# The copy of the turned probabilities out of PSUM, moved from ScalarE to VectorE

## The diff under test

The copy of a turned block leaves ScalarE's program, where it was the last item of a step, and enters VectorE's, after the step's sums of squares and ahead of the context eviction. Its waits (`turned`, and `pv_done` for the buffer) and its signal (`pt_ready`) are the same; an activation with Copy becomes a tensor_copy.

```diff
@@ scalar engine
-            def turned_rows(m):
-                i = m % 2
-                act.wait_ge(turned, m + 1)
-                if m >= 2:
-
-                    act.wait_ge(pv_done, m - 1)
-                cols = (CHUNKS[split_tile(m)[2]] + 2) * P
-                act.activation(pt[:, i, 0:cols], T[:, 0:cols], ACT.Copy).then_inc(pt_ready, 1)
...
-                if 0 <= m - LAG_TURN < TILES:
-                    turned_rows(m - LAG_TURN)
@@ vector engine
+            def turned_rows(m):
+                i = m % 2
+                dve.wait_ge(turned, m + 1)
+                if m >= 2:
+
+                    dve.wait_ge(pv_done, m - 1)
+                cols = (CHUNKS[split_tile(m)[2]] + 2) * P
+                dve.tensor_copy(pt[:, i, 0:cols], T[:, 0:cols]).then_inc(pt_ready, 1)
...
                 for n in units_at("sum", m):
                     sum_squares(n)
+                if 0 <= m - LAG_TURN < TILES:
+                    turned_rows(m - LAG_TURN)
                 if (q := CONTEXT_AFTER.get(m - LAG_PV)) is not None:
                     context(q)
```

## The program it belongs to

```python
x = L0_attn_hidden_states                      # (4, 1024, 256), 16 heads of 128
xn = _layernorm(x, axis=-1)
...
tv, ti = jax.lax.top_k(sc, TOPK)               # sparse: 8 of the compressed entries
...
pw = e / jnp.maximum(e.sum(axis=-1, keepdims=True), 1e-09)
ctx_sparse = jnp.einsum('bhsk,bhskd->bhsd', pw, v_g)
...
pl = jax.nn.softmax(sl, axis=-1)               # local: the window of 256 keys
ctx_local = jnp.einsum('bhcqk,bhckd->bhcqd', pl, vw).reshape(Bq, NH, Sq, D)
merged = (ctx_sparse + ctx_local) * 0.5
out = merged.transpose(0, 2, 1, 3).reshape(Bq, Sq, NH * D) @ Wo + bo
...
g = _silu(_L0_ffn_ref(xn, ...))                # silu, product, Walsh-Hadamard, W2
x = x + s * g
```

## Where the time went without the edit

| | before |
|---|---|
| time, median of 3 runs | 335.6 us (335.43 to 351.25) |
| profiled execution: time / span of its slowest core | 336.0 us / 334.2 us |
| spans of the eight cores | 327.6 to 334.2 us |
| busy PE / PEld | 300.0 us (90%) / 234.5 us (70%) |
| busy DVE / ACT / POOL | 220.7 (66%) / 236.4 (71%) / 212.9 us (64%) |
| chain that ended last | PE 61%, ACT 16%, DVE 8%, POOL 7%, issue 6%, DMA 2% |
| first and last copy of a turned block | start at 83.7 and 326.8 us |

### Profiler output for the unedited kernel

The page is one execution under the profiler, slowest core; times in us unless marked ns, Lnnn a source line. Parts: engine busy times, 40 slices in busy tenths (PEclk is TensorE's granted clock), DMA queues, the critical chain, the costliest instruction groups (busy, mean ns, idle before and its releaser), DMA issues.

```text
span 334.2 us, 6674 instructions; the slowest of 8 cores (327.6 to 334.2 us)
## 1 busy us (share of the span) xinstructions
PE 300.0 (90%) x1994; PEld 234.5 (70%) x1994; DVE 220.7 (66%) x848; ACT 236.4 (71%) x674; POOL 212.9 (64%) x271
## 2 busy tenths in 40 slices
PE   8298978868999999999999996999999999899974
PEld 8287855445778787877676664687777888778753
DVE  0888545778887768587868868547777585644421
ACT  1244636499997979797987869479879496867730
POOL 4228533998997546759799999977775633602320
PEclk9789899999999999999999999799999999999999
DMA  6993251222453534126523313404231111120000
GB/s 160 345 311 149 65 192 60 43 83 66 126 97 63 34 94 33 32 66 212 144 55 68 93 31 68 125 1 51 46 66 31 34 31 34 31 49 0 20 16 16
DMA packets 41412, 27.08 MB, mean 81 GB/s; under 512 B 35456, under 2 KB 37632, under 8 KB 40864
## 3 DMA queue, kind: packets, MB, share of 16 engines
q1 hardware_dynamic: 41376, 26.66, 33.1%
HBM read 17.47 MB, written 0.52 MB: 54 GB/s over the span
## 4 chain that ended last, share of the span: by engine, by line
PE 61%; ACT 16%; DVE 8%; POOL 7%; issue 6%; DMA 2%; ACTq 0%; POOLq 0%; DVEq 0%
PE proj L1160 14%; PE context L1248 12%; PE proj L1373 8%; PE turn L1231 5%; PE proj L1352 5%; PE score L1160 5%; PE proj L1363 4%; ACT pt L722 4%; DMA wof<-x 2%; ACT prob L670 2%; ACT prob L673 2%; POOL rot L492 2%; ACT sq L618 1%; ACT rhl L663 1%; POOL rot L495 1%
## 5 line engine op out<-in xcount | busy, mean ns | idle before, releaser
L492 POOL TENSOR_TENSOR rot<-y,tabc 128x512 f32<-128x512 f32 x36 | 46.7, 1296 | 47.3 <-issue 31.8
L722 ACT ACTIVATE pt<-turn 128x512 f32<-128x512 f32 (+1 forms) x64 | 34.2, 534 | 38.7 <-PE turn L1231 38.1
L517 POOL TENSOR_SCALAR prob<-prob,rden 128x256 f32<-128x256 f32 x64 | 34.8, 547 | 34.5 <-DVE rden L943 34.5
L1248 PEld LDWEIGHTS context<-pt,cvf 128*128 128x128 f32 x192 | 29.2, 191 | 21.4 <-ACT pt L722 17.9
L881 DVE TENSOR_TENSOR rhl<-rot,rhl 128x512 f16<-128x512 f32 x33 | 31.4, 951 | 16.6 <-ACT rhl L663 16.4
L1248 PE MATMUL context<-pt,cvf 128*128 128x128 f32 x192 | 35.2, 293 | 7.5 <-ACT pt L722 6.5
L1248 PE MATMUL context<-pt,vf 128*128 128x128 f32 x256 | 39.5, 277 | 0.0
L670 ACT ACTIVATE prob<-sloc,nm,rq 128x256 f32<-128x256 f32 x64 | 37.7, 589 | 0.1
L1231 PE MATMUL turn<-cs,prob 128*128 128x128 f32 x224 | 35.4, 275 | 1.4 <-POOL prob L517 1.4
L1160 PE MATMUL proj<-wch,xnh 128*128 128x512 f16 x80 | 30.6, 382 | 5.9 <-POOL wcl L477 4.6
L1248 PEld LDWEIGHTS context<-pt,vf 128*128 128x128 f32 x256 | 34.2, 194 | 0.0
(11 more groups left out here) (147 smaller groups left out, 769.0 us busy)
## 6 DMA issues: line engine op xcount, KB each, us to landing
wst<-wqkv SPq DMA_DIRECT2D x12, 512.0 KB, 4.5
qkb_in<-qkb SPq DMA_DIRECT2D x8, 256.0 KB, 3.7
wof<-wo SPq DMA_DIRECT2D x1, 2048.0 KB, 7.6
stage<-w1t SPq DMA_DIRECT2D x1, 1024.0 KB, 15.1
stage<-w3t SPq DMA_DIRECT2D x1, 1024.0 KB, 17.2
stage<-w2t SPq DMA_DIRECT2D x1, 1024.0 KB, 6.6
wof<-x SPq DMA_DIRECT2D x1, 640.0 KB, 7.3
w2f<-tables SPq DMA_DIRECT2D x1, 528.0 KB, 13.9
```

Of the source, the lines that this page charges most:

```text
L492: pool.tensor_tensor(to, of, over_heads(tabc[:, tab, :]), ALU.mult).then_inc(rot_parts, 1)
L517: pool.tensor_scalar(prob[:, m % PB, C:W], prob[:, m % PB, C:W], rden[:, m % PB, 1:2], 1.0, ALU.mult, ALU.mult).then_inc(p_ready, 1)
L722: act.activation(pt[:, i, 0:cols], T[:, 0:cols], ACT.Copy).then_inc(pt_ready, 1)
L1248: ins = pe.matmul(X[q % 2][:, h * P:h * P + P], v, pt[:, i, cols], start=(n == 0), stop=(n == len(jobs) - 1))
```

## Measured

New time over old: 1.0207, so slower.

| | kernel before | changed kernel |
|---|---|---|
| time, median | 336.07 us (335.43 to 351.25, 4 runs) | 342.88 us (342.11 to 343.35, 4 runs) |
| profiled execution: time / span of its slowest core | 336.0 / 334.2 us | 342.11 / 340.3 us |
| busy PE / PEld | 300.0 / 234.5 us | 299.7 us (88%) / 235.4 us (69%) |
| busy DVE / ACT / POOL | 220.7 / 236.4 / 212.9 us | 253.4 (74%) / 212.7 (63%) / 214.1 us (63%) |
| granted clock, by core | 0.98 to 0.99 | 0.985 to 1.00 |

The ratio is 1.0207, 95% interval 1.0172 to 1.0242: slower by about 7 us. The execution of 351.25 us was one in a slower state of the chip, and the ratio leaves it out. The granted clock isn't the reason. At a mean clock of 0.985 the cores of the kernel before had spans of 331.9 and 331.2 us, those of the changed kernel 338.3 to 340.3 us, and the one core that had the full clock throughout still took 333.3 us.

What follows compares the result with a forecast made beforehand. TensorE was taken as the bound, held up by late copies. 4 us returned, 6.5 us of delay behind low halves and little for the maxima made net +2.5 us: predicted 338 us, range 329 to 351 us.

Steps and rivals of the forecast that it cites:

- a mechanism that did not come: Way to slower: VectorE limits the middle stages, each of 64 steps about 0.25 us longer, 351 us; chance of slower 0.33.
- What bounds it: Where the change acts, TensorE bounds the kernel, busy 29.9 of 30 us from 130 to 160 us, held up by late copies.
- 4 us returned of the 8: Context's loads and matmuls on TensorE: punctual copies could return at most 8 us; 4 us estimated to come back.
- one that the forecast named without giving it a term: ScalarE reaches later tasks earlier, so some of VectorE's 16.6 us wait for the high halves may go.
- 16 steps of 0.4 us, 6.5 us: Busy middle: copies behind a low half come later; some 16 such steps delay TensorE by 0.4 us each, 6.5 us.
- The delay of the next maxima costs little: On VectorE the added copy delays the next maxima by 0.6 us, costing little since they wait for scores anyway.
- The copy's length: Copy on VectorE, estimated from the bias addition: 684 ns for 512 columns, 0.53 us for 384, 39 us in all.
- VectorE's fill: From 160 to 190 us, about eight added copies, 5 us, bring VectorE to 28.7 of 30 us, nearly full.

## Afterwards

### Why the prediction was partly right

The forecast was 338 us, within 329 to 351, no change within 2% and leaning slower. Measured were 342.88 us, 1.0207 of the kernel before, interval 1.0172 to 1.0242: inside the range, the side it leaned to, 5 us above the likeliest time and on the edge of the 2%. That the range held is in part luck, since its upper end stood on a mechanism that did not come.

**The main cause.** The turned block's copy stands between TensorE's turn and TensorE's next context, so a late copy idles the engine that bounds the kernel. On VectorE it comes later: TensorE's idle time before the contexts grew from 7.5 to 15.0 us (medians over the cores), nearly all of the 7.7 us by which its whole idle time grew in the mean (28.9 to 36.6 us). On core 3, 6.3 of the 6.8 us of growth there are at copies that started over 0.1 us after their turn. The runs split the loss into three parts that add up by construction. Work of the copy's length put on VectorE while ScalarE still copied cost 2.7 us (339.45 us, ratio 1.008), and left the idle time before the contexts at 7.5 us. Letting the context wait for a copy in VectorE's program, with ScalarE kept as busy as before, cost another 16.7 us (355.37 us, ratio 1.0576), with 24.7 us of idle time before the contexts. Freeing ScalarE of the copy and its wait gave back 12.4 us (342.88 us, ratio 1.0207). The split depends on the order in which the parts are taken; that the middle one is the largest loss does not hang on small differences.

**Why it is later.** ScalarE had been there first at 33 of 64 tiles, starting its copy within 0.1 us of the end of the turn, and stood 38.1 us at the place of the copy, waiting for turned blocks. VectorE was there in time at 22 to 24 tiles, and stood 8.1 us. When a turn ends, it is often in the middle of a tile's maxima and marks, a bias, a low half or a sum, and it works in order. Moving the copy ahead of the sum of squares took 344.72 us, ahead of the low half too 346.1 us, so neither earlier place cures it, and shortening the sums by 14.4 us in all took 341.71 us, no difference in time that can be told. Each time some of the wait moved: to VectorE's own wait for the turned block (13.3, 16.1 and 12.4 us, from 8.1), or, with the copy moved ahead, to ScalarE, waiting for the sums. A place ahead of the maxima and marks was not tried.

**What bounds it: right.** The forecast took TensorE as the bound, held up by copies. Its matmuls were busy 300.0 us of 334.2 before and 299.7 us of 340.3 after, and the loss is its idle time. With the copy cut to 128 columns on VectorE, that idle time fell back to 29.2 us in the mean and the kernel took 334.3 us.

**"4 us returned of the 8": missed.** The forecast took 8 us as the most that punctual copies could return to TensorE, and let half of it come back because ScalarE would no longer be late. But of the 7.5 us that TensorE stood before the contexts, 4.1 us were at copies that were punctual already: only 3.4 us were there to be returned (core 3). Tile by tile, the idle time shrank at four contexts, by 1.4 us, and grew at others by 8.2 us. The 12.4 us that the freed ScalarE gave back are no such return: they count from a kernel in which VectorE's copies came later still. One way by which they came is one that the forecast named without giving it a term: VectorE's idle time ahead of the low half fell from 16.6 to 4.3 us, and with ScalarE's load kept the wait for the high halves was 11.0 us again. What share of the 12.4 us went that way is not shown.

**"16 steps of 0.4 us, 6.5 us": half of the delay, and too small.** The delay was put to copies behind a low half. On core 3 the steps with a low half ahead of the copy (directly, or with a sum of squares between them) cost 3.8 us more idle time than before, in eight tiles. After 20 of the 24 copies directly behind a low half TensorE had no idle time before the context, which mostly started 0.4 to 6.7 us after the copy's end. Another 2.9 us came in four steps without a low half, where the copy stood behind a bias and a sum of squares, 0.5 us in one behind another item, and 1.0 us in 13 tiles with punctual copies, which are longer on VectorE. The delays come to 8.2 us where the sum had 6.5. With the return of 1.4 instead of 4 us that makes 6.8 us instead of 2.5, the 6.8 us by which the median grew.

**"The delay of the next maxima costs little": right for the maxima, but another item was left out.** VectorE's wait for scores, 12.3 us, fell to 4.4 us with the load alone and to 0.6 us in the changed kernel: the slack that the argument leaned on was there, and was all spent. But the load alone cost 2.7 us, and by a path that the sum had put at nothing: the eviction of the context stands right behind the added work, and TensorE's idle time before the output projections that read it grew from 1.9 to 5.0 us (to 3.4 us in the changed kernel; means over the cores).

**The copy's length: right, and left out of the path.** The estimate of 684 ns and 0.53 us for 512 and 384 columns met 682 and 552 ns, 39.5 us in all. But ScalarE needs 586 and 482 ns for the same. Where the context waits for the copy, the difference goes straight to TensorE; the sum had no such term. On core 3 the idle time grew by 0.07 to 0.10 us at 13 contexts whose copies were punctual in both kernels, 1.0 us in all. The Trainium skill, "VectorE: DVE Perf Modes", section "Why PSUM operands drop a tier", says that an fp32 operand in PSUM holds the engine to its plain rate. The trace agrees: 130 ns for 128 more columns, about 1 ns a column. Its section "Specifications" sets ScalarE nearer to PSUM than VectorE, which goes with ScalarE's shorter copies here.

**VectorE's fill.** The forecast had 28.7 of 30 us between 160 and 190 us, the changed kernel shows 27.4. The worst case built on it, VectorE as the limit of every step at 351 us, did not come, and 14.4 us less work on VectorE without a change to the copy moved the time by no more than about 1 us. The Trainium skill, "Perfetto Trace Analysis", section "Identifying the Most-Contended Engine", ranks VectorE and ScalarE by occupancy. By that rule ScalarE, at 71% against VectorE's 66%, was the one to relieve of the two. The trace does not bear that out here: the move made them 63% and 74% and the kernel slower, and with the sums shortened, which took 14.4 us off VectorE, the time stayed what it was within the noise.

What stays open: how the 12.4 us divide between ScalarE's freed work and its freed wait, as no run kept the wait alone; how much of the 16.7 and 12.4 us is due to two side effects of the run that kept ScalarE busy, whose copies on ScalarE took 0.035 us longer and whose low halves took 1,078 ns in the mean instead of 919; and how much of the loss of the two reordered kernels is the collisions with GpSimd told of below.

### What to carry to other kernels

For a copy between two instructions of the bounding engine, ask which engine is already standing there when its input is ready, not only which one has the lower busy share: ScalarE waited 38 us for turned blocks, and started 33 of 64 copies within 0.1 us of them, VectorE 22 to 24. Price such a move in three parts, the added load, the lateness of the handed-over result, and what the freed engine gives back to others that wait for it; here they were about +3, +17 and -12 us, and the small sum hid large terms. And look behind the new work, not only at it: what stood after it, the eviction of the context, was what made the load alone cost 3 us. Shortening the handover itself, by 0.32 us a tile (20.5 us in all), was worth 8.6 us, where taking 14.4 us off the same engine elsewhere brought about 1 us.

### What the hardware showed besides

The low half, a VectorE tensor_tensor of two SBUF operands, took 0.68 to 0.69 us wherever no GpSimd instruction overlapped it, and up to 2.78 us where one did. On core 3 of the kernel with the copy ahead of the low half, one started at 160.26 us just after a GpSimd addition of 1,024 columns (160.11 to 162.47 us) and ended at 163.02, 0.55 us after it. The Trainium skill, "SBUF — State Buffer", section "SBUF: two separate sides", says that such a VectorE instruction and a GpSimd one that reads SBUF exclude each other for the whole instruction; the trace agrees. So moving an item of VectorE's by half a microsecond can cost two, where it falls under a long GpSimd instruction. The copy from PSUM kept 0.54 to 0.69 us throughout.

TensorE's clock fell on some cores after it had stood idle. On core 3 of the kernel before it stood 3.05 us waiting for a weight's low half (wcl, until 209.36 us). From 210.0 us the granted clock was 0.5, the lower of its two levels (1.2 GHz), for 3.4 us, which makes a mean of 0.66 over 5 us:

```profile
...
205.00:210.00 5.00, 1.95 (x16) 1.29 (x15) 3.66 (x17) 4.97 (x16) 5.00 (x8) 1.00 0.66 160
210.00:215.00 5.00, 5.00 (x26) 3.76 (x25) 2.60 (x5) 1.60 (x5) 4.92 (x7) 0.66 0.32 85
...
```

Core 4 of the same execution stood 2.96 us at the same place and kept the full clock:

```profile
...
205.00:210.00 5.00, 2.04 (x13) 1.36 (x13) 2.75 (x14) 3.96 (x12) 5.00 (x8) 1.00 0.78 172
210.00:215.00 5.00, 5.00 (x29) 3.10 (x28) 3.71 (x12) 2.92 (x8) 4.92 (x7) 1.00 0.41 92
...
```

From one copy of a turned block to the fourth after it, around this place, it took 20.1 us on core 3 and 18.4 us on core 4, so that one such stretch is worth about 1.7 us, a quarter of the effect studied here. All 16 cores of the two profiled executions stood 2.96 to 3.09 us there; the lower clock followed on five of the eight before and on three of the eight after.
